# Weight quantisation moved from the preparation into the expert stage, smaller side pieces beside the matrix inverse, and the attention output projection in three split passes

**Profile.** One profiled execution on the slowest core, in us unless ns is written; L12 is line 12 of the kernel. 1 busy time (PEld: TensorE's weight loads), 2 busy tenths in 40 slices (PEclk: granted clock), 3 DMA queues, 4 the chain that ended last, 5 costly groups with the idle time before them and its releaser, 6 DMA issues. The chain is left out here.

```text
span 576.9 us, 12083 instructions
## 1 busy us (share of the span) xinstructions
PE 507.5 (88%) x4504; PEld 352.8 (61%) x4510; DVE 426.0 (74%) x1012; ACT 360.8 (63%) x682; POOL 164.9 (29%) x205
## 2 busy tenths in 40 slices
PE   7887768799999999999998699999998665998797
PEld 3564535467888878788886467777777452333333
DVE  4997967757666586766764588888888177599877
ACT  0265974446464655646453467888889392899593
POOL 2000000090010101100000377777776065456300
PEclk9999977999999999999999989999999777899979
DMA  7760000003222232322210000000000000000024
GB/s 196 251 260 1 2 0 0 1 7 114 85 93 86 88 86 77 103 76 97 81 47 1 1 2 4 2 4 3 3 4 3 1 1 1 2 0 1 0 95 197
DMA packets 16554, 29.93 MB, mean 52 GB/s; under 512 B 4696, under 2 KB 4984, under 8 KB 16240
## 3 DMA queue, kind: packets, MB, share of 16 engines
q1 hardware_dynamic: 13312, 25.56, 13.2%
q10 hardware_dynamic: 3056, 3.56, 2.0%
q0 software_dynamic: 128, 0.03, 0.0%
HBM read 24.84 MB, written 4.31 MB: 51 GB/s over the span
## 5 line engine op out<-in xcount | busy, mean ns | idle before, releaser
L942 ACT ACTIVATE moe_high<-moe_act_h 128x512 fp32r<-128x512 f32 x64 | 40.4, 631 | 61.6 <-DVE moe_act_h L1024 60.5
L1313 POOL TENSOR_TENSOR att_probs<-att_probs,att_inv 128x512 f32<-128x512 f32 x64 | 67.7, 1088 | 32.9 <-DVE att_inv L1274 32.9
L1089 POOL COPY mask_pad<-gate_high 128x32 f32<-128x32 f32 x16 | 6.1, 410 | 214.9 <-POOLq L601 111.4
L1007 DVE TENSOR_TENSOR moe_low<-moe_act_h,moe_high 128x512 fp32r<-128x512 f32 x64 | 46.0, 719 | 26.5 <-ACT moe_high L942 25.4
L1024 DVE TENSOR_TENSOR moe_act_h<-moe_act_h,big 128x512 f32<-128x512 f32 x56 | 38.6, 688 | 19.9 <-ACT moe_act_h L953 19.9
L834 PE MATMUL moe_bank<-moe_high,w_high 128*128 128x512 f32 x128 | 51.3, 400 | 2.2 <-DVE moe_low L1007 2.0
L953 ACT ACTIVATE moe_act_h<-moe_bank,b 128x512 f32<-128x512 f32 x64 | 43.7, 683 | 12.2 <-PE moe_bank L805 12.0
L1344 ACT ACTIVATE att_probs_t<-att_bank 128x512 f32<-128x512 f32 x64 | 37.4, 610 | 21.1 <-PE att_bank L1201 21.1
L834 PE MATMUL moe_bank<-moe_high,w_low 128*128 128x512 f32 x128 | 50.3, 393 | 0.0
L834 PE MATMUL moe_bank<-moe_low,w_high 128*128 128x512 f32 x128 | 50.3, 393 | 0.0
L1643 PE MATMUL ffi_bank<-ffi_xq,gu_t 128*128 128x512 bf16 (+1 forms) x188 | 46.3, 392 | 3.8 <-DVE big L1668 3.3
(11 more groups left out here) (273 smaller groups left out, 1240.7 us busy)
## 6 DMA issues: line engine op xcount, KB each, us to landing
big<-gate_dram SPq DMA_DIRECT2D x56, 256.0 KB, 3.1
x_all<-in_x SPq DMA_DIRECT2D x8, 512.0 KB, 6.4
out<-ffo_y SPq DMA_DIRECT2D x8, 512.0 KB, 2.6
big<-in_w ACTq DMA_DIRECT2D x1, 1024.0 KB, 8.7
big<-in_w SPq DMA_DIRECT2D x1, 1024.0 KB, 9.7
big<-in_down ACTq DMA_DIRECT2D x1, 704.0 KB, 6.9
big<-in_gate ACTq DMA_DIRECT2D x1, 640.0 KB, 4.7
big<-in_up ACTq DMA_DIRECT2D x1, 640.0 KB, 5.9
```

Source lines behind the costliest of these rows:

```text
L942: nc.scalar.activation(high[:, n % 2, :], act_h[:, n % 2, :], ACT.Copy).then_inc(high_ready, 1)
L1007: nc.vector.tensor_tensor(low[:, n % 2, :], act_h[:, n % 2, :], high[:, n % 2, :].bitcast(F32), ALU.subtract).then_inc(low_ready, 1)
L1313: nc.gpsimd.tensor_tensor(part, part, bcast_last(inv[:, g, :], SEQ), ALU.mult).then_inc(norm_ready, 1)
```

**Starting point.**

| what | value |
|---|---|
| time, median of 3 runs (lowest to highest) | 575.59 us (571.48 to 575.97) |
| the profiled execution: its own time, its span | 578.72 us, 576.9 us |
| busy over the span: PE, DVE, ACT, POOL | 507.5, 426.0, 360.8, 164.9 us |
| 60 to 75 us (elimination): PE, DVE, ACT busy | 11.19, 13.82, 14.90 us |
| 75 to 90 us (its end, transposes of weights): PE, DVE, ACT busy, granted clock | 8.62, 9.27, 8.04 us, 0.77 |
| 90 to 95 and 95 to 100 us (`route`): granted clock | 0.59 and 0.73 |
| 200 to 240 us (`experts`): PE, DVE, ACT, POOL busy | 39.55, 27.86, 21.91, 1.94 us |
| 340 to 380 us (`attention`): PE, DVE, ACT, POOL busy | 39.37, 35.85, 31.45, 31.21 us |
| eight bf16 transposes of quantised weights on PE (at 80.59 us) | 1.03 us |
| last vector operation of the elimination (at 84.36 us) | 0.28 us |

**Task.**

```python
# block 0: low-rank conditioning, then a mixture of 8 experts (top 2)
mtr    = orthogonalize(mode_to_rank)       # gram = raw.T @ raw; cholesky; inverse; q = raw @ inv_chol.T; signs
proj   = einsum('bsd,kd->bsk', x, input_basis) * spectral_coeff[:, None, :]
hidden = einsum('bsk,kr->bsr', proj, mtr) * rank_coeff[:, None, :]
h      = einsum('bsr,ro->bso', hidden, output_basis)
x      = x + moe(h)                        # softmax router, top 2; gelu(h @ W1[n] + b1[n]) @ W2[n] + b2[n]
# block 1: masked attention with 16 heads of width 16, then a quantised gated FFN
out    = attention(x @ Wq.T, x @ Wk.T, x @ Wv.T, mask) @ Wo.T
xn     = out / rms(out) * rms_scale * (1 + sc) + shift
xq     = act_fake_quant(xn)
gate, up = xq @ weight_fake_quant(w_gate).T, xq @ weight_fake_quant(w_up).T     # 704 x 256 each
x      = x + act_fake_quant(silu(gate) * up) @ weight_fake_quant(w_down).T
# weight_fake_quant: scale = max|w| of a row / 127; clip(round(w / scale), -128, 127) * scale
```

**Patch.** Three things change. The int8 weights of the second block are no longer quantised and transposed in `prepare`: row maxima move to VectorE in the first expert chunk, scaling, rounding, clipping and conversion to GpSimd behind its masks (14 row tiles, three passes each), and the 36 transposes to TensorE in chunks 2 to 4, with six copies on ScalarE. The side pieces that stay in `prepare` are cut into halves, at most one in each elimination step; the slots start at row 6 instead of 12, projections alternate between two buffers, and the small work behind the elimination is fused. In `attention` the output projection of full float32 becomes three float32r passes: ScalarE writes the high part, VectorE the low part from PSUM, and the copy of the projected result moves from VectorE to ScalarE.

```diff
+        LAST_SLOT = at
+        FIRST_SLOT = 6
+
+        def step_after(kind, n):
+
+            size = 1 if kind == "modulation" or (kind, n) == ("fold", 0) else TILES
+            return (slot_of[kind, n] + size - 1 + FIRST_SLOT) // 2
+
+
+        wanted = [(step_after("project", c) + 3, "low", c, h) for c in range(CHUNKS) for h in range(2)]
+        later = [(step_after("fold", i) + 2, "fold_low", i, h) for i in range(3) for h in range(2 if i else 1)]
+        later += [(step_after("modulation", 0) + 1, "modulation", i, 0) for i in range(KT)]
+        later += [(step_after("modulation", 0) + 3, "modulation", 0, 1)]
+        later += [(2 + i, "second_bias", i, 0) for i in range(3)]
+        piece_at = {}
+        for first, kind, n, part in wanted + sorted(later):
+            while first in piece_at:
+                first += 1
+            piece_at[first] = (kind, n, part)
+        assert max(piece_at) < R // 2 - 1
...
                     if c == 2:
-
                         sp.dma_start(raw_t[:, :], io["raw_t"]).then_inc(ld_raw_t, 16)
-                        sp.wait_ge(ld_ffn, 16 * 7)
                     sp.dma_start(w["x"][:, :, c * CH:(c + 1) * CH], io["x"][c]).then_inc(ld_x[c], 16)
...
-                def shift(tiles):
-
-                    act.wait_ge(inv_ready, 1)
-                    for i in tiles:
-                        rows = rows_gu[:, i, :] if i < 2 * MT else rows_d[:, i - 2 * MT, :]
-                        nc.scalar.activation(rows, rows, ACT.Identity, scale=inv[:, i:i + 1],
-                                             bias=w["magic"][:, 0:1]).then_inc(shifted, 1)
-
...
-                def integers(i):
-                    rows, ints, _ = quant_parts[i]
-                    act.wait_ge(clipped, i + 1)
-                    nc.scalar.activation(ints, rows, ACT.Copy, bias=-MAGIC).then_inc(ints_ready, 1)
...
-                def turn(i):
-
-                    pe.wait_ge(ints_ready, (2, 3, 3, 5, 5)[i])
-                    if i >= 2:
-                        pe.wait_ge(turned_used, i - 1)
...
                     slot(j - FIRST_SLOT)
                     slot(j - FIRST_SLOT + 1)
-                    occupy(nc, w, bank[6], 4 if j < FIRST_SLOT else 2)
+                    occupy(nc, w, bank[6], 2 if FIRST_SLOT <= j < FIRST_SLOT + LAST_SLOT else 5)
+                pe.wait_ge(row_used, R // 2 + 1)
+                nc.tensor.transpose(bank[0][0:R, 0:R], elim[:, R:2 * R], ident[0:R, 0:R]).then_inc(m_turned, 1)
                 pe.wait_ge(m_copied, 1)
-                nc.tensor.transpose(bank[0][0:R, 0:R], elim[:, R:2 * R], ident[0:R, 0:R]).then_inc(m_turned, 1)
-                pe.wait_ge(m_copied, 2)
...
-                def low(c):
+                def low(c, h):
                     v.wait_ge(proj_high, c + 1)
-                    part = w["hid"][R:P, c * CH:(c + 1) * CH]
-                    nc.vector.tensor_tensor(part, proj[R:P, :], part.bitcast(F32), ALU.subtract).then_inc(proj_low, 1)
-
-                def fold_low(i):
+                    half = slice(h * CH // 2, (h + 1) * CH // 2)
+                    part = w["hid"][R:P, c * CH:(c + 1) * CH][:, half]
+                    nc.vector.tensor_tensor(part, proj[R:P, c % 2, half], part.bitcast(F32), ALU.subtract).then_inc(proj_low, 1)
...
+                def fold_low(i, h):
                     v.wait_ge(fold_high, i + 1)
-                    n = P if i == 0 else CH
-                    high = w["rw_high"][:, :] if i == 0 else w["w1_high"][:, (i - 1) * CH:i * CH]
-                    out = w["rw_low"][:, :] if i == 0 else w["w1_low"][:, (i - 1) * CH:i * CH]
-                    nc.vector.tensor_tensor(out, bank[2 + i][:, 0:n], high.bitcast(F32), ALU.subtract).then_inc(fold_used, 1)
-
-                def modulation(i):
-
-                    v.wait_ge(mod_ready, 1)
-                    me.add(nc.vector.tensor_scalar(w["shift"][:, i, :], bank[2][:, i * BATCH:(i + 1) * BATCH], bc[:, i:i + 1],
-                                                   None, ALU.add))
-                    me.link(nc.vector.tensor_scalar(w["gain"][:, i, :], bank[2][:, (KT + i) * BATCH:(KT + i + 1) * BATCH],
-                                                    bc[:, KT + i:KT + i + 1], 1.0, ALU.add, ALU.add))
-                    me.add(nc.vector.tensor_scalar(w["gain"][:, i, :], w["gain"][:, i, :], rms_w[:, i:i + 1], None,
-                                                   ALU.mult))
-
-                def masks(i):
+                    n = P if i == 0 else CH // 2
+                    half = slice(h * n, (h + 1) * n)
+                    high = w["rw_high"][:, half] if i == 0 else w["w1_high"][:, (i - 1) * CH:i * CH][:, half]
+                    out = w["rw_low"][:, half] if i == 0 else w["w1_low"][:, (i - 1) * CH:i * CH][:, half]
+                    nc.vector.tensor_tensor(out, bank[2 + i][:, half], high.bitcast(F32), ALU.subtract).then_inc(fold_used, 1)
...
-                def largest(i):
-
-                    if i == 0:
-                        v.wait_ge(ld_ffn, 16 * 7)
...
-                def clip(i):
-                    rows, _, tiles = quant_parts[i]
-                    v.wait_ge(shifted, tiles)
-                    nc.vector.tensor_scalar(rows, rows, MAGIC + QMAX, MAGIC - QMAX - 1, ALU.min, ALU.max).then_inc(clipped, 1)
...
                 def side(n):
 
-                    for c in range(CHUNKS):
-                        if n == slot_of["project", c] + TILES + 4:
-                            low(c)
-                    for i in range(3):
-                        if n == slot_of["fold", i] + (TILES if i else 1) + 2:
-                            fold_low(i)
-                    if n in CONSTANT_SLOTS:
-                        constants(CONSTANT_SLOTS.index(n))
-                    if n in LARGEST_SLOTS:
-                        largest(LARGEST_SLOTS.index(n))
-                    if n == LARGEST_SLOTS[-1] + 2:
-                        row_scales()
-                    if n in CLIP_SLOTS:
-                        clip(CLIP_SLOTS.index(n))
-                    if n in MODULATION_SLOTS:
-                        modulation(MODULATION_SLOTS.index(n))
-                    if n in MASK_SLOTS:
-                        masks(MASK_SLOTS.index(n))
-
-                CONSTANT_SLOTS = (-4, -2, 0)
-                LARGEST_SLOTS = (2, 4, 6, 10, 14, 16, 18, 22)
-                CLIP_SLOTS = (26, 28, 32, 36, 40)
-                MODULATION_SLOTS = (44, 48)
-                MASK_SLOTS = (24, 33)
+                    kind, i, part = piece_at.get(n, (None, 0, 0))
+                    if kind == "low":
+                        low(i, part)
+                    elif kind == "fold_low":
+                        if i == 0:
+                            selection()
+                        fold_low(i, part)
+                    elif kind == "modulation":
+                        modulation(i, part)
+                    elif kind == "second_bias":
+                        second_bias(i)
...
                     nc.vector.scalar_tensor_tensor(rows, second[:, :], col[:, 1:2], rows, ALU.mult, ALU.add).then_inc(row_used, 1)
-                    side(j - FIRST_SLOT)
-                    side(j - FIRST_SLOT + 1)
+                    side(j // 2)
                     v.wait_ge(row_used, j // 2 + 2)
 
-                me.link(nc.vector.tensor_tensor(scratch[:, :], elim[:, 0:R], ident[0:R, 0:R], ALU.mult))
-                nc.vector.tensor_reduce(col[:, 3:4], scratch[:, :], AX_X, ALU.add).then_inc(chol_done, 1)
-                nc.vector.sem_inc(m_copied, 1)
+                nc.vector.scalar_tensor_tensor(scratch[:, :], elim[:, 0:R], 1.0, ident[0:R, 0:R], ALU.mult, ALU.mult,
+                                               accum_out=col[:, 3:4]).then_inc(chol_done, 1)
                 v.wait_ge(m_turned, 1)
...
-                me.link(nc.vector.tensor_scalar(q_t[:, 0, :], bank[1][0:R, 0:R], col[:, 5:6], None, ALU.mult))
-
-                me.link(nc.vector.tensor_tensor(scratch[:, :], q_t[:, 0, :], raw_t[:, :], ALU.mult))
-                me.link(nc.vector.tensor_reduce(col[:, 7:8], scratch[:, :], AX_X, ALU.add))
+
+                me.link(nc.vector.scalar_tensor_tensor(scratch[:, :], bank[1][0:R, 0:R], 1.0, raw_t[:, :], ALU.mult, ALU.mult,
+                                                       accum_out=col[:, 7:8]))
                 me.link(nc.vector.tensor_scalar(col[:, 7:8], col[:, 7:8], 0.0, 2.0, ALU.is_ge, ALU.mult))
-                me.link(nc.vector.tensor_scalar(col[:, 7:8], col[:, 7:8], -1.0, None, ALU.add))
-                me.link(nc.vector.tensor_scalar(q_t[:, 1, :], q_t[:, 0, :], col[:, 7:8], None, ALU.mult))
-                nc.vector.tensor_copy(q_t[:, 0, :], q_t[:, 1, :]).then_inc(q_signed, 1)
+                me.link(nc.vector.tensor_scalar(col[:, 7:8], col[:, 7:8], -1.0, col[:, 5:6], ALU.add, ALU.mult))
+                nc.vector.tensor_scalar(q_t[:, :, :], bcast_mid(bank[1][0:R, 0:R], 2), col[:, 7:8], None,
```

(149 more changed lines are left out.)

112 lines of the change are left out of this document (53 added, 59 removed).

**Forecast.** Preparation was taken as bound by the elimination loop between VectorE and TensorE, the experts by TensorE. Terms of -9.5, -1.3, -2, +1, +4.6, +0.5 and +2 summed to -4.7 us, 570.9 us; predicted 571 us, 564 to 578 us.

**Outcome.** Faster: a run takes 1.4% less time than it did.

| | before | changed |
|---|---|---|
| time, median (lowest to highest), 10 runs each on one chip | 575.81 us (571.48 to 578.09) | 567.28 us (563.11 to 573.07) |
| ratio to before, 95% interval | | 0.9855 [0.9819, 0.9891] |
| span of the profiled execution | 576.9 us | 568.4 us |

The account below looks back on a forecast made before the run.

Parts of the forecast that it names:

- early loads: Preparation: the earlier need for the first input chunk and bias may cost 1 us.
- Elimination, forecast 9.5 us less: Preparation: small pieces and no transposes leave 2.16 us per step nearly everywhere, about 9.5 us less than 79 us.
- The step of 2.16 us: Elimination: a step with a side piece of 0.42 us takes 2.16 us; 32 of them are 69 us.
- Work behind the elimination, forecast 1.3 us less: Behind the elimination: fused operations and the earlier square root give another 1.3 us.
- Routing at a higher clock, forecast 2 us less: Routing: TensorE's clock of 0.59 to 0.73 was expected to stay higher, worth 2 us.
- The forecast reason: End of preparation: TensorE no longer starves there, so its clock in the routing stays higher.
- Experts, forecast 5.1 us more: Experts, bound by TensorE: transposes add 4.6 us; 0.5 us is allowed for GpSimd's quantisation and the maxima.
- The 36 transposes, forecast at 4.6 us: Experts: 36 transposes on TensorE, priced at eight in 1.03 us, add 4.6 us.
- forecast were 0.5 us for these: Experts: quantisation on GpSimd and the maxima should hide; 0.5 us was allowed.
- Attention, forecast 2 us more: Attention: later maxima, partly made up by transposes reaching ScalarE earlier, cost 2 us in all.
- The forecast wait: Attention: maxima wait for ScalarE's copy and VectorE's subtraction of 0.69 us, starting at 409.1 instead of 408.82 us.
- the step of the prediction that gave 0.1 us each: Attention: after part comes back through transposes reaching ScalarE earlier, later maxima make each step 0.1 us longer.

**Why the prediction was right, and where its sum was off.**

Forecast were 571 us, 564 to 578 us, a gain of 4.7 us; measured were 567.3 us against 575.8 us, 8.5 us. The main cause of the gain is the one forecast: the quantisation of the feed-forward weights no longer sits beside the matrix inverse (the elimination, 32 steps between TensorE and VectorE). It cost 8.4 us there and costs 2.5 us in the experts, by the traces. Three costs in the sum were too high (transposes, attention, early loads), and one gain, in the routing, was none. With that quantisation left out of the kernel before and only constants written in its place, the kernel took 568.7 us instead of 578.6 us, ratio 0.983 [0.977, 0.989]. In the changed kernel the elimination takes 68.2 us instead of 78.5 us in the traces. With the quantisation out of the old preparation it takes 70.1 us, or 71.4 us in a trace where one step waits for a load.

- **Elimination, forecast 9.5 us less and 1 us back for early loads: held, 10.2 us less.** The step of 2.16 us that the prediction took from an undisturbed step of before was the right unit. Most of the gain comes from removing work and its waits and a smaller part from cutting pieces small: with whole pieces the changed kernel takes 568.9 us in all, the same ratio to before, 0.986. Without the first step, whose length changes with TensorE's pace, the elimination takes 76.0 us before, 67.7 us with all quantisation left out, 67.2 us in the changed kernel with whole pieces and 65.4 us with halves. Transposes and their copies alone, left out of the kernel before, shortened the elimination by 2.6 us, an estimated 3.4 us but for a slow clock in one step; by subtraction, maxima, shifts, clips and conversions make up the rest of the 8.4 us. The 1 us for early loads was not needed: the changed elimination has no step that waits for a load, while in two of the five traces with the old order of loads one step waited for 0.9 or 1.2 us.
- **Work behind the elimination, forecast 1.3 us less: 1.3 us.** 5.4 us became 4.2 us. The three kernels with the fused operations have 4.2 us here in their traces, the five with the old ones 5.4 to 5.9 us, with the quantisation or without. The fused operations and the earlier square root were not measured apart.
- **Routing at a higher clock, forecast 2 us less: the stage took 1.5 us less, by luck, and it was no gain.** It took 25.0 instead of 26.5 us, and the clock of TensorE was full in it, where it had been 0.59 and 0.73 from 90 to 95 and 95 to 100 us. The forecast reason, that TensorE no longer starves before it, does not hold. With only the attention changed, or only the transposes left out, routing took 25.0 us with the old preparation ahead of it; with all quantisation left out and a short elimination ahead, it took 25.7 us with 0.68 granted in its first 5 us. And the time comes back right behind: the next stretch, to the first second layer of the experts, took 6.2 us in the two traces with the long routing and 7.5 to 7.9 us in the six others. Both together are 32.6 us before, 32.8 us changed, and 31.9 to 32.9 us in all eight.
- **Experts, forecast 5.1 us more: the transposes were priced more than three times too high.** The second layers got 3.7 us longer, from 187.1 to 190.8 us; leaving the quantisation out of them takes back 2.5 us in the trace. The 36 transposes, forecast at 4.6 us, account for at most 1.3 us of these: the three chunks that hold twelve each are 0.6, 0.3 and 0.3 us longer than without them. They were priced at 1.03 us for eight, read where the granted clock was 0.50. At full clock six take 0.51 us from the first start to the last end. The other 1.2 us of the 2.5 us fall on the first two chunks, which hold maxima and GpSimd's passes and no transposes; forecast were 0.5 us for these, and the first chunk alone differs by 0.5 us between traces of the same code. The last 1.2 us of the 3.7 us are there with the quantisation left out too, about 0.18 us in each chunk, in all three kernels with the changed preparation, and their cause is open.
- **Attention, forecast 2 us more: no effect.** The attention change alone gave a ratio of 0.9993 [0.9962, 1.0024]. The forecast wait is there: the maxima now come behind ScalarE's copy and VectorE's subtraction, 0.62 us of idle time and 0.69 us of work. That it makes the steps longer, the step of the prediction that gave 0.1 us each, is not shown. The last thirteen steps take 7.53 us each before and 7.60 us in the changed kernel, but 7.46 us with the attention change alone, and 7.61 us in a trace with the old attention. TensorE's part became shorter by 0.1 to 0.2 us, where 0.3 to 0.4 us was forecast. The stage as a whole, 136.2 us before and 135.3 us changed, can't decide it: with the old attention it took 132.2 to 136.2 us in four traces, with the new one 133.0 to 136.0 us. Much of this lies in the last two projections, 3.4 us each in the trace of before at a clock of 0.54 and 0.58, and 1.9 and 2.0 us at full clock in another trace of the same code.
- **What the sum did not have: TensorE's clock elsewhere.** Three short stretches differ by 1.6 or 1.7 us each between the two traces with the same work for TensorE in them, ahead of the first second layer (+1.6 us), from the last second layer to the first scores (+1.7 us), and `ffn_out` (-1.6 us). Together they add 1.7 us. The forecast sum was -4.7 us and the traces have -8.5 us. Of the 3.8 us between them, 2.9 us are the attention, 1.7 us the elimination, 1.4 us the second layers; 0.5 us in the routing and these 1.7 us go the other way. These parts are those of one pair of traces; by the spreads given here only the elimination and the experts are resolved in it.

The price of the transposes, eight in the elimination of the kernel before and then six in the experts of the changed one:

```profile
80.59 1.03 PE L371 MATMUL prep_bank<-ident_b,big 128*128 128x128 bf16 x8
```

```profile
182.29 0.51 PE L790 MATMUL moe_bank<-ident_b,big 128*128 128x128 bf16 x6
```

The next windows show the clock in two of the three short stretches; columns are the window, its length, busy time and count for PE, PEld, DVE, ACT and POOL, the granted clock as a share of full speed, DMA share and GB/s. Before the first second layer, in the kernel before and then in the changed kernel:

```profile
118.00:120.00 2.00, 1.96 (x12) 0.95 (x11) 0.19 (x1) 0.60 (x1) 1.77 (x7) 1.00 0.00 0
```

```profile
105.00:107.00 2.00, 2.00 (x8) 1.32 (x7) 0.74 (x2) 0.49 (x1) 0.84 (x5) 0.50 0.00 0
```

And in `ffn_out`, again before and changed:

```profile
553.00:555.00 2.00, 2.00 (x6) 0.74 (x5) 1.24 (x2) 2.00 (x3) 0.00 (x0) 0.50 0.00 0
```

```profile
546.00:548.00 2.00, 2.00 (x11) 0.88 (x9) 2.00 (x5) 2.00 (x3) 0.00 (x0) 1.00 0.02 8
```

At 1.2 GHz, a clock of 0.50, six matmuls fit in 2 us where eleven fit at 2.4 GHz. Across the eight traces of this case the stretch ahead of the first second layer is 6.2 us twice and 7.5 to 7.9 us six times, the one before the first scores is 15.6 to 15.8 us four times and 17.3 to 17.4 us four times, and `ffn_out` is 27.3 or 27.7 us twice and 25.4 to 25.8 us six times, whatever was changed. In the changed trace TensorE had been idle for 1.9 us before it went on at the low clock at 305.55 us; the trace of before had the same 1.93 us of idle time and stayed at full clock. The Trainium skill, "TensorE: Matmul & The Clock Gate", section "Part 1: The HAM clock gate", says that the number of matmuls at half clock at the start varies from one run of the same kernel to the next. The traces agree with it by TensorE's pace, although the granted clock of their rows reads 1.00 in both: the first five fillers of the elimination took 2.32 us in one trace and 1.25 us in another of a kernel that is the same up to there. The runs of the changed kernel spread as well, from 563.1 us at a mean granted clock of 0.979 to 570.5 us at 0.961. A single pair of traces therefore can't give the size of an effect of 2 us, and in the attention not even one of 4 us; the ratios over many runs do better, with intervals of about 2 to 3.5 us either way.

Left open: what the slots that start at row 6 and the new order of the loads are worth each. With the first step set aside, 0.5 us (67.7 to 67.2 us) is left for both together, beside 1.8 us for the halves.

**What to carry to other kernels.**

Beside a latency-bound loop between two engines, put only pieces that wait for nobody. A piece of 0.7 us without a wait cost 0.26 us here, while one that waited for ScalarE cost 2.2 us and a transpose in front of the row broadcast 3.2 us. Work moved from such a loop into a throughput-bound stage comes cheap: about 8 us left the elimination with the quantisation and 2.5 us came back in the experts.
Read the price of a matmul only together with the granted clock of its stretch, and judge effects of a few microseconds by repeated times, or by the same stretch in several traces, and not by one pair of traces. When a stretch got shorter, look at the next one too: 1.5 us saved in the routing stood as 1.6 us more right behind it.

**What the runs showed of the hardware.**

GpSimd's plain writes can hold up vector copies until they are over. With a write of 128x3072 and one of 128x1536 bf16 elements by GpSimd, 2.68 and 1.40 us, two vector copies that otherwise take 0.23 and 0.18 us lasted 5.12 and 5.00 us, and the kernel began its elimination 3.9 us late. With these writes moved behind the masks in the experts, the copies took 0.23 and 0.18 us again and the elimination began at 5.5 us. The Trainium skill, "SBUF — State Buffer", section "Who interferes with whom", describes a pair of ports that VectorE in some modes and GpSimd hold exclusively, one for the length of an instruction while the other blocks. The copies that end when the writes end agree with it, while their recorded starts, 0.8 and 1.0 us ahead of the first write, leave open which of the two engines had the ports first. In the experts the same pair of engines met more mildly: the vector multiplications by the gate (128x512) took 723 ns on average with GpSimd's quantisation beside them and 688 ns without.

TensorE's clock can fall behind a late load, and without one. With all quantisation left out of the old preparation, a vector operation waited 0.91 us for a load, TensorE was idle for 1.33 us, and the next eight projection matmuls took 2.07 us at a granted clock of 0.50, instead of 1.16 us. With only the transposes left out, no load was late and TensorE was idle for 0.83 us at this place, as in the kernel before; the same eight matmuls took 2.07 us there too, at a clock of 0.50, and 1.16 us in the kernel before. So the wait is not shown to be what lowered the clock.
